# K projected one batch ahead beside the maxima, the router moved behind the queries, and a new order of the first two steps

## What was changed

On TensorE `project_k` of the next batch moves from behind `shifted_scores` to between `weigh_values` and `turn_peaks` (one batch nearer: b+1 instead of b+2), and `route` moves from there to behind `project_q`, writing `K_BANK` instead of `V_BANK`. The waits between Q, V, K and the logits on their banks change with it. ScalarE's order follows: K's copies first, the logits' copy last. The first two steps get an order of their own on all four engines; `shifted_scores(0)` comes before `project_v(1)`, `turn_x(2)` and `project_bv`. Twenty transpositions of the identity, of which nothing is read, are put ahead of TensorE's first step. The biases bk and bq get semaphores of their own.

```diff
+    WARM = 20
@@ GpSimd
             normalize_x(0)
+            attention_constants()
             normalize_x(1)
-            attention_constants()
             pool.wait_ge(sm["masks_done"], 5)
             own_queries(0)
+            normalize_x(2)
             routing_constants()
-            normalize_x(2)
@@ ScalarE
-            act.dma_start(bk_sb[:], bkT).then_inc(sm["bias_in"], 16)
-            act.dma_start(bq_sb[:], bqT).then_inc(sm["bias_in"], 16)
+            act.dma_start(bk_sb[:], bkT).then_inc(sm["bk_in"], 16)
+            act.dma_start(bq_sb[:], bqT).then_inc(sm["bq_in"], 16)
...
-                a.copy(logits[:, b], V_BANK[:, 0:E]).then_inc(sm["logits_taken"], 1)
+                a.copy(logits[:, b], K_BANK[:, 0:E]).then_inc(sm["logits_taken"], 1)
...
-            act.wait_ge(sm["bias_in"], 16 * 5)
+            take_xT(0)
             act.wait_ge(sm["masks_done"], 6)
             take_k(0)
-            take_xT(0)
+            act.wait_ge(sm["bq_in"], 16)
             take_q(0)
-            take_xT(1)
             act.wait_ge(sm["consts_pool"], 3)
             take_v(0)
+            take_xT(1)
             take_k(1)
             take_q(1)
-            take_xT(2)
             for b in range(LAST):
-                if live(b - 3):
-                    take_logits(b - 3)
-                if live(b + 1):
+                if b == 1:
+                    take_q(2)
+                    take_xT(3)
+                if live(b + 1) and b > 0:
+                    take_k(b + 1)
                     take_v(b + 1)
                 if live(b):
                     exps(b)
-                if live(b + 2):
-                    take_k(b + 2)
+                if b == 0:
+                    take_v(1)
+                    take_xT(2)
+                elif live(b + 2):
                     take_q(b + 2)
                 if live(b - 2):
                     take_x2T(b - 2)
-                if live(b + 3):
+                if live(b + 3) and b > 0:
                     take_xT(b + 3)
+                if live(b - 3):
+                    take_logits(b - 3)
+            act.wait_ge(sm["bias_in"], 16 * 3)
@@ VectorE
-                dve.wait_ge(sm["bias_in"], 16 * 5)
+                dve.wait_ge(sm["bk_in"], 16)
...
-            stats_x(3)
             dve.wait_ge(sm["consts_pool"], 3)
             for b in range(LAST):
                 if live(b):
                     maxima(b)
                 if b == 0:
-                    dve.wait_ge(sm["bv_ready"], 1)
-                    v.tensor_tensor(bo_all[:], U_BANK[:, 0:D], bo_sb[:], ALU.add).then_inc(sm["bo_done"], 1)
+                    stats_x(3)
                 if live(b):
                     shift_queries(b)
+                if b == 0:
+                    dve.wait_ge(sm["bv_ready"], 1)
+                    dve.wait_ge(sm["bias_in"], 16 * 3)
+                    v.tensor_tensor(bo_all[:], U_BANK[:, 0:D], bo_sb[:], ALU.add).then_inc(sm["bo_done"], 1)
@@ TensorE, waits
 route:      -q_taken b+5, -v_taken b+4, +k_taken b+5; writes K_BANK
 project_k:  +logits_taken b-4
 project_v:  -logits_taken b-3
 project_q:  -logits_taken b-4
 turn_peaks: xT_taken b+3 (2 for b = 0)
 turn_x:     q2_done b-2 (b-1 for b <= 2)
@@ TensorE, order
+            for _ in range(WARM):
+                t.transpose(V_BANK[:, 0:P], ident[:], ident[:])
+            turn_x(0)
             project_k(0)
-            turn_x(0)
             project_q(0)
-            turn_x(1)
             for b in range(LAST):
                 if live(b):
                     scores(b)
                 if b == 0:
                     project_v(0)
-                    project_k(1)
-                    project_q(1)
-                    turn_x(2)
-                    project_bv()
+                    turn_x(1)
+                if b == 1:
+                    project_q(2)
                 if live(b - 1):
                     weigh_values(b - 1)
-                if live(b - 3):
-                    route(b - 3)
+                if b == 1:
+                    turn_x(3)
+                if live(b + 1):
+                    project_k(b + 1)
                 if live(b):
                     turn_peaks(b)
-                if live(b + 1):
+                if b == 0:
+                    project_q(1)
+                elif live(b + 1):
                     project_v(b + 1)
                 if live(b):
                     shifted_scores(b)
-                if live(b + 2):
-                    project_k(b + 2)
+                if b == 0:
+                    project_v(1)
+                if live(b + 2) and b > 0:
                     project_q(b + 2)
+                if live(b - 3):
+                    route(b - 3)
                 if live(b - 2):
                     turn_x1(b - 2)
-                if live(b + 3):
+                if b == 0:
+                    turn_x(2)
+                    project_bv()
+                elif live(b + 3):
                     turn_x(b + 3)
                 if live(b - 1):
                     project_o(b - 1)
```

More of the change, by code:

```diff
@@ L148, in cross_attention_moe_kernel @@
         records = nc.dram_tensor("records", [NTOK, 2 * D], F32).ap()
-        names = """consts_pool masks_done wq_in wk_in wv_in wo_in wr_in bias_in w2_in b2_in bv_in
+        names = """consts_pool masks_done wq_in wk_in wv_in wo_in wr_in bias_in w2_in b2_in bv_in bk_in bq_in
             bv_rep_done bv_ready bo_done ln1_stats ln1_aggr ln1_root xn_done xb_done xT_ready xT_taken q_ready q_taken qa_done
@@ L717, in route @@
                 pe.wait_ge(sm["x2T_taken"], b + 1)
-                wait_for(pe, "q_taken", b + 5)
-                wait_for(pe, "v_taken", b + 4)
+                wait_for(pe, "k_taken", b + 5)
                 wait_for(pe, "logits_taken", b)
@@ L723, in route @@
                 for c in range(KC):
-                    ins = t.matmul(V_BANK[:, 0:E], x2T[:, c], wr_sb[:, c], start=(c == 0), stop=(c == KC - 1))
+                    ins = t.matmul(K_BANK[:, 0:E], x2T[:, c], wr_sb[:, c], start=(c == 0), stop=(c == KC - 1))
                 ins.then_inc(sm["logits_ready"], 1)
@@ L731, in project_k @@
                 wait_for(pe, "k_taken", b)
+                wait_for(pe, "logits_taken", b - 4)
                 for m in range(KC):
@@ L739, in turn_peaks @@
                 pe.wait_ge(sm["max_done"], b + 1)
-                wait_for(pe, "xT_taken", b + 3)
+                wait_for(pe, "xT_taken", b + 3 if b > 0 else 2)
                 wait_for(pe, "x2T_taken", b - 2)
@@ L749, in project_v @@
                 wait_for(pe, "q_taken", b + 1)
-                wait_for(pe, "logits_taken", b - 3)
                 for c in range(KC):
@@ L756, in turn_x @@
                 pe.wait_ge(sm["xn_done"], b + 1)
-                wait_for(pe, "q2_done", b - 2)
+                wait_for(pe, "q2_done", b - 2 if b > 2 else b - 1)
                 wait_for(pe, "xT_taken", b)
@@ L789, in project_q @@
                 wait_for(pe, "q_taken", b)
-                wait_for(pe, "logits_taken", b - 4)
                 for m in range(KC):
```

## The program it belongs to

```python
x = x + xattn(layernorm(x), ctx, ctx)     # Q = n @ Wq.T + bq, K = c @ Wk.T + bk, V = c @ Wv.T + bv
                                          # softmax(Q K^T / 4) V per head, then @ Wo.T + bo
n = layernorm(x)
expert = argmax(n @ wr + br)              # one of 8 for each token
x = x + gelu(n @ w1[expert] + b1[expert]) @ w2[expert] + b2[expert]
```

## Where the time went without the edit

| | |
|---|---|
| median of 3 runs | 382.21 us (380.76 to 382.96) |
| the profiled execution | 382.08 us, of which 380.4 us are the span from the first to the last instruction |
| attention part, start | 0 to about 40 us: TensorE busy 2.48 of the first 10 us, 8.19 of the second, 18.21 of the 20 behind them |
| attention part, middle | 40 to 160 us: TensorE busy 115.10 of 120, VectorE 86.76, GpSimd 71.08, ScalarE 63.69 |
| end of attention, tables | 160 to 205 us: TensorE busy 20.36 of 45, granted clock 0.65 |
| experts | 205 us to the end: TensorE busy 167.58 of 175, granted clock 0.98 |

### Profiler output for the unedited kernel

How to read it: one execution, slowest core, us unless ns; L and a number is a source line. 1 busy time by engine, 2 the same in 40 slices (tenths; PEclk the granted TensorE clock), 3 DMA queues, 4 the chain that set the end, 5 groups by cost and what they waited for, 6 DMA issues and landing times. The chain is left out here.

```text
span 380.4 us, 9157 instructions
## 1 busy us (share of the span) xinstructions
PE 331.9 (87%) x3283; PEld 284.3 (75%) x3283; DVE 155.8 (41%) x349; ACT 137.2 (36%) x427; POOL 152.9 (40%) x382
## 2 busy tenths in 40 slices
PE   2799999999999999874335999999999999999991
PEld 2577777777777777653215999999999999999991
DVE  1417777777777766762751112112112111111110
ACT  1365555555555555321000533233233224224320
POOL 3874666666666644433343042232232233221111
PEclk9999999999999999996555999999999999999997
DMA  6980444444400000001056545645744644764300
GB/s 187 316 291 3 140 139 140 140 140 140 140 30 29 30 29 31 30 29 55 1 175 212 221 158 195 247 157 173 252 167 169 249 177 171 199 231 141 119 0 0
DMA packets 28698, 51.87 MB, mean 136 GB/s; under 512 B 3117, under 2 KB 18607, under 8 KB 28528
## 3 DMA queue, kind: packets, MB, share of 16 engines
q1 hardware_dynamic: 24720, 43.00, 32.7%
q0 software_dynamic: 2944, 8.13, 7.6%
q10 hardware_dynamic: 992, 0.17, 0.3%
HBM read 45.01 MB, written 7.21 MB: 137 GB/s over the span
## 5 line engine op out<-in xcount | busy, mean ns | idle before, releaser
L463 ACT ACTIVATE hT<-bank,b_sb 128x128 f32<-128x128 f32 x184 | 52.3, 368 | 105.0 <-PE bank L886 104.9
L886 PEld LDWEIGHTS bank<-xeT,w_slot 128*128 128x128 f32 x736 | 87.0, 195 | 1.1
L886 PE MATMUL bank<-xeT,w_slot 128*128 128x128 f32 x736 | 87.0, 277 | 0.0
L900 PE MATMUL bank<-w_sb,hT 128*128 x368 | 83.1, 379 | 0.0
L900 PEld LDWEIGHTS bank<-w_sb,hT 128*128 128x128 f32 x368 | 68.2, 190 | 8.4
L337 POOL DMA_INDIRECT out<-y_sb,scatter_i x23 | 23.2, 1007 | 126.2 <-DVE y_sb L667 121.0
L652 DVE COPY xeT<-bank 128x256 f32<-128x256 f32 x23 | 9.8, 425 | 81.8 <-PE bank L876 81.8
L517 DVE TENSOR_REDUCE peaks<-bank 128x4 f32<-128x512 f32 x64 | 39.8, 685 | 7.2 <-PE bank L693 7.2
L408 ACT ACTIVATE probsT<-bank 128x512 f32<-128x512 f32 x64 | 33.1, 603 | 15.7 <-PE bank L771 15.7
L667 DVE TENSOR_TENSOR y_sb<-gathered,bank 128x256 f32<-128x256 f32 x23 | 9.7, 422 | 56.5 <-PE bank L900 56.5
L531 DVE RECIPROCAL recips<-bank 128x256 f32<-128x256 f32 x16 | 28.0, 1748 | 1.5 <-PE bank L712 1.5
(11 more groups left out here) (125 smaller groups left out, 409.2 us busy)
## 6 DMA issues: line engine op xcount, KB each, us to landing
w_slot<-in_w SPq DMA_DIRECT2D x23, 1024.0 KB, 5.4
w_sb<-in_w SPq DMA_DIRECT2D x8, 1024.0 KB, 6.0
records<-record SPq DMA_DIRECT2D x16, 256.0 KB, 2.1
gathered<-in_x SPq DMA_DIRECT2D x3, 512.0 KB, 7.8
gathered<-in_ctxT SPq DMA_DIRECT2D x3, 512.0 KB, 7.6
b_sb<-in_b SPq DMA_DIRECT2D x1, 1024.0 KB, 9.3
gathered<-records,gather_i POOLq DMA_INDIRECT x23, 3.9
out<-y_sb,scatter_i POOLq DMA_INDIRECT x23, 2.4
```

The costliest lines, as they stand in the source:

```text
L463: ins = a.activation(hT[:, s % 2, c], H_BANK[s % 2][c // 4][:, P * (c % 4):P * (c % 4 + 1)], ACT.Gelu, bias=b1_sb[:, bass.ds(e * FC + c, 1)])
L886: ins = t.matmul(H_BANK[s % 2][f // 4][:, P * (f % 4):P * (f % 4 + 1)], w1_slot[:, s % 2, c, P * f:P * (f + 1)], xeT[:, s % 2, c], start=( ...
L900: ins = t.matmul(Y_BANK[s % 2][:, 0:D], hT[:, s % 2, c], w2_flat[:, bass.ds(e * (FC * D) + c * D, D)], start=(c == 0), stop=(c == FC - 1))
```

## On the chip

New time over old: 0.9723, so faster.

The changed kernel takes 371.62 us (median of 4 runs, 370.5 to 372.86), the kernel before 382.58 (380.76 to 383.03): a ratio of 0.9723, 95% interval 0.9675 to 0.9771. The forecast was 371.0. The profiled execution has a span of 368.5 us from its first to its last instruction, 11.9 less than before; the sum had said 369.3.

The account below looks back on a forecast made before the run. TensorE, busy 19.35 of 20 us mid-attention, bounds the steady part; a wait chain and half pace hold the start. -7.7 + 0.5 - 0.8 - 3.0 - 0.3 + 0.2 = -11.1 gives 371.0 us, range 369.2 to 374.8.

Parts of the forecast that it names:

- The first steps: Start of the kernel, up to `shifted_scores(0)`: new order brings it to 16.2 us instead of 23.91, 7.7 less.
- the sum's case for that: Start, with the clock at the upper level throughout: `shifted_scores(0)` at 15.7 us.
- a clock that stays down: Start, first projections and scores at half pace: `shifted_scores(0)` at 19.25; as rival 1, 374.0 us, chance 0.18.
- The transpositions: Twenty ahead of TensorE's first step: end by 6.8, cost at most 0.3; whether they raise the clock left open.
- the rival in which they don't: Rival 1, at the start: transpositions do nothing, clock rises late, `shifted_scores(0)` at 19.25; 374.0 us, chance 0.18.
- Moved behind: V(1), `turn_x(2)`, `project_bv`, Q(2) behind `shifted_scores(0)`: 18.4 to `shifted_scores(2)` against 17.94, 0.5 given back.
- Steady batches: Attention loop: a batch takes 9.25 instead of 9.55, 0.30 less; ten batches 3.0 less.
- the upper bound: Batch gain of 0.36, if `turn_peaks` to `shifted_scores` (1.41) also shrinks, its transpositions no longer starting from a standstill.
- Maxima and ScalarE: Covers in the steady batch: maxima hidden by 0.20; ScalarE's copies with slack of 0.35 or more.
- Rivals 2 and 3: Rival 2: steady gain taken back, 374.3 us, chance 0.07; rival 3: ScalarE becomes the bound, 389, chance 0.03.
- The end: From 164.84 on: `route(15)` waits for the copy of batch 14's logits, now behind the transposition's copy; 0.2 more.
- Sum: Whole kernel: all terms together -11.1, giving 369.3 on the profiled span and 371.0 us as time.

Follow-up runs that it names:

- bias_wait: The changed kernel with `bk_pair` again waiting for the transfers of bo, br and b1 that it doesn't read; median 375.32 us.
- warm_alone: The kernel before with only the twenty transpositions added at the start; median 381.41 us, ratio 0.9997.
- cover_ahead: The changed kernel with V(1), `turn_x(2)` and `project_bv` back ahead of `shifted_scores(0)`, ScalarE's copies of them ahead of the exponentials; median 374.42 us.
- no_warm: The changed kernel without the twenty transpositions at the start (`WARM = 0`); median 373.98 us, ratio 0.9832.
- more_dve: The changed kernel with one unused statistics instruction on VectorE ahead of the maxima of every batch from 1 on; median 373.20 us.
- more_dve_two: The changed kernel with two unused statistics instructions on VectorE ahead of the maxima; median 376.43 us.
- steady_alone: The kernel before with only the change of the steady batches, first steps as before; median 377.66 us, ratio 0.9899.
- no_warm_again: The changed kernel without the twenty transpositions at the start, in another set of runs; median 375.09 us, ratio 0.9828.
- split_shift: The changed kernel, its shifted scores starting on one half of the queries once VectorE has shifted that half; median 368.45 us, ratio 0.9676.

## Looking back

### Why the prediction was right

*The first steps*: 16.2 forecast, 15.85 measured. The clock rose early, and the sum's case for that had 15.7; 16.2 was a choice between the cases. The chain held step by step: wq was the last to come for Q(0) (forecast 8.5, measured 8.68), `scores(0)` 10.45 against 10.62, `turn_peaks` 14.2 against 14.44. That the order carries the gain and the clock is its condition was half said: I priced a clock that stays down and one that rises in time, but not one that falls again. bias_wait and warm_alone show it doing that, in gaps of 2.1 and 2.6. In the changed kernel, where TensorE's longest wait of this stretch is 1.04, the clock stays up; the clock alone, on the long chain, is worth nothing in the time. Taken back one at a time, three pieces cost 2.5 (cover_ahead), 1.55 (bias_wait) and about 0.8 (no_warm) of the 8.06 gained. The rest of the order (x's transposition ahead of K, K(1) and Q(1) beside the maxima, GpSimd's order) was changed in no run by itself; what each is worth there stays open.

*The transpositions*: I left open whether they raise the clock, and gave the rival in which they don't 0.18. They raise it: K(0) takes 1.06 with them and 1.91 without (no_warm). They end at 5.71, ahead of `turn_x(0)`, and so cost nothing.

*Moved behind*: 18.4 forecast from `shifted_scores(0)` to (2), 18.75 measured (10.00 and 8.75). Of the missing 0.35, 0.30 is in the first of the two distances, 9.7 by my sum: `scores(1)` starts 3.45 after `shifted_scores(0)` (15.85 to 19.30), since the exponentials end at 19.15, where my parts give 3.24; I had put the 0.2 for the exponentials into the second distance alone. cover_ahead shows that the place was right: the three steps cost 2.5 ahead of that wait, and in it only what they displace, 1.25.

*Steady batches*: 9.25 forecast, 9.19 measured; the gain of 0.36 is the upper bound, not the 0.30 that I took. The term that was too large is `turn_peaks` to `shifted_scores`, which shrank from 1.41 to 1.35 as in the case that I had kept for the bound. From Q to `project_o` it is 1.83 as forecast, by two errors that cancel: `route` takes 0.37 (73.05 to 73.42) where I took 0.50, and Q ahead of it 0.99 instead of the 0.89 that it had behind K. Maxima and ScalarE: the covers were 0.20 and 0.43 against 0.20 and 0.35 or more; more_dve and more_dve_two bear out the first. Rivals 2 and 3 did not occur, and steady_alone shows the gain without the rest.

*The end*: `route(15)` waits 0.62 for the copy of the logits where it waited 0.46 for that of the transposition, so 0.16 for the 0.2 forecast. Beside it the tail was 0.8 longer, with the clock fallen within 4 us of `shifted_scores(15)`, where in the kernel before it held for 8, and the step from the tables to the first gathered block 1.0 shorter; neither was forecast, and they cancel in this execution (15.85 + 136.99 + 17.31 + 20.96 + 177.4 = 368.5).

*Sum*: -11.1 forecast, -11.9 measured on the span. The start gave 0.36 more than forecast and the way to `shifted_scores(15)` 0.34 more (3.94 instead of 3.6); the tail took 0.8 and the step ahead of the experts gave back 1.0, neither of them in the sum. That the median, 371.62, lies within 0.6 of the forecast is in part luck: the third column alone moves by more than that between kernels that are equal there. Open is how much of the upper group of the runs without the transpositions is the tail and how much the start.

### What to carry to other kernels

Where an engine is nearly always busy, look for the step whose wait has the wrong cover: exchanging a short independent step with a longer one ahead of a wait removed the wait here and gained 0.36 a batch, without any work being saved. A raised clock was worth something here only where the work arrived before it fell, so shorten the chain first and count the gaps afterwards. And before moving work ahead of a long transfer or a long activation, ask which engine will idle behind it, and what stands in that wait already: the same three steps cost 2.5 us ahead of the exponentials, and beside them 1.25, for the work that had filled the wait before.

### What the runs showed of the hardware that was not expected

- The clock fell inside a chain of short gaps, not only in long idleness: in the changed kernel TensorE waited 0.72 and 0.97 ahead of two steps (those at 151.44 and 152.84) and was busy 1.16 of the 2 us from 152 to 154; from there to 158 the granted clock went from 1.00 to 0.50.
- When it falls goes with how long the tail takes. Where the third column is 16.0 to 16.4 (before, no_warm, no_warm_again, split_shift), the granted clock stays at 1.00 for 8 us behind the start of `shifted_scores(15)`. Where it is 17.3 (after, more_dve), the clock is 0.56 to 0.59 in the third to sixth of these microseconds and 1.00 again behind them. Where it is 18.6 to 19.4, the clock falls within the first 4 and is 0.50 in the fifth and sixth. In all of these that have the changed kernel's order and no split, TensorE was busy 0.44 of the 2 us ahead of that step; what decides when the clock falls no run shows.
- A VectorE statistics instruction of 0.39 to 0.42 costs 0.31 in a row of others and 0.22 ahead of the maxima.
- An ordinary float32 matmul of 128 columns is two records in the trace (60 for 30), a transposition one (30 for 30); each takes about 0.11 from start to start at the upper clock.
